# Block buffers cleared in pieces in the middle stretch, the ring freed earlier, and transposes between the table products

### What is the reference?

```python
x = x + L0_gnn(layernorm(x), src, dst, edge_weight)  # agg[dst] += x[src]*w; agg @ weight
x = x + L0_ffn(layernorm(x)[None])   # one gate for all tokens; two experts of 8, GELU
x = x + L1_gnn(layernorm(x), src, dst, edge_type_8)  # mean per (dst, type) @ W[type], + x @ W_root + bias, relu
x = x + L1_ffn(layernorm(x)[None])   # each token to its two best of 8 experts
```

### What was edited?

- The two block buffers are larger (75 pieces of 128 rows each, where they had 62 and 64) and are cleared inside the loop of the middle stage, three pieces of each per batch, ahead of the batch's table stores. The wait for them counts 50 transfers instead of 2.
- VectorE raises the ring semaphore right after the fifth chunk of the table is normed. A scratch row that lay in the ring's buffer now lies in the index buffer, and the index computation stands behind it.
- The transposes of the next batch's h0 on TensorE, and their copy on ScalarE, stand between the table products of the two tiles of a batch, not at the head of the next batch.

```diff
-    xbuf = [nc.dram_tensor(f"xbuf{n}", (SET_BLKS[n] * BLK, D), F32, kind="Internal").ap() for n in range(2)]
+    xbuf = [nc.dram_tensor(f"xbuf{n}", (NB * 3 * P, D), F32, kind="Internal").ap() for n in range(2)]
...
-            turn_of = first_use[0:1, 0:NB * TURNS].rearrange("p (b i) -> p b i", b=NB)
+            turn_of = idx1[0:1, 0:NB * TURNS].bitcast(F32).rearrange("p (b i) -> p b i", b=NB)
...
-            pool.wait_ge(s["xbuf_clear"], 32)
+            pool.wait_ge(s["xbuf_clear"], 32 * NB)
...
-            for n in range(2):
-                sp.dma_start(xbuf[n].rearrange("(a p) d -> a p d", p=P),
-                             x[NP - P:NP, :].unsqueeze(0).to_broadcast([2 * SET_BLKS[n], P, D])).then_inc(s["xbuf_clear"], 16)
...
             with sp.Fori(0, NB) as b:
+                for n in range(2):
+                    sp.dma_start(xbuf[n].rearrange("(a p) d -> a p d", p=P)[bass.ds(b * 3, 3), :, :],
+                                 x[NP - P:NP, :].unsqueeze(0).to_broadcast([3, P, D])).then_inc(s["xbuf_clear"], 16)
                 store_table(b)
...
@@ ScalarE; TensorE has the same split into transpose_h0 and first_products
-            def table_part(b):
+            def table_part(b, between=lambda: None):
...
                 for t in range(2):
+                    if t == 1:
+                        between()
...
+            transposed_h0(0)
             experts_part(0)
-            with act.Fori(1, NB) as b:
+            transposed_h0(1)
+            with act.Fori(1, NB - 1) as b:
                 experts_part(b)
-                table_part(b - 1)
+                table_part(b - 1, between=lambda: transposed_h0(b + 1))
+            experts_part(NB - 1)
+            table_part(NB - 2)
             table_part(NB - 1)
...
@@ VectorE
                     dve.drain().then_inc(s["table0_normed"], 1)
 
+            dve.drain().then_inc(seg[0]["added"], RINGS[0])
             dve.wait_ge(s["edges_in"], 80)
...
             for r in range(R):
...
                 v.tensor_scalar(hot[:, r % 2, :], types_flat, float(r), None, ALU.is_equal).then_inc(s["hot_ready"], 1)
-
-            dve.drain().then_inc(seg[0]["added"], RINGS[0])
```

More of the change, by code:

```diff
@@ L658, in _, with transposed_h0, experts_part @@
                                      ).then_inc(s["chosen_scaled"], 1)
-            def experts_part(b):
+            def transposed_h0(b):
                 act.wait_ge(s["h0T_ps"], b + 1)
                 nc.scalar.copy(h0T[:, :, :].rearrange("p k t -> p (k t)"), bank[0][:, :]).then_inc(s["h0T_sb"], 1)
+            def experts_part(b):
                 for u in range(4):
@@ L803, in _, with transpose_h0, first_products @@
             pe.wait_ge(s["chosen_scaled"], 2)
-            def first_products(b):
+            def transpose_h0(b):
                 pe.wait_ge(s["h0_ready"], b + 1)
                 transposes(bank[0], h0, s["h0T_ps"])
+            def first_products(b):
                 pe.wait_ge(s["h0T_sb"], b + 1)
@@ L835, in transpose_hn, with table_products @@
                 transposes(bank[0], hn, s["hnT_ps"])
-            def table_products(b):
+            def table_products(b, between=lambda: None):
                 pe.wait_ge(s["hnT_sb"], b + 1)
                 for t in range(2):
+                    if t == 1:
+                        between()
                     for r in range(4):
@@ L852, in table_products @@
                     mm.then_inc(s["root_ps"], 1)
+            transpose_h0(0)
             first_products(0)
             second_products(0)
-            with pe.Fori(1, NB) as b:
+            transpose_h0(1)
+            with pe.Fori(1, NB - 1) as b:
                 first_products(b)
@@ L860, in _ @@
                 second_products(b)
-                table_products(b - 1)
+                table_products(b - 1, between=lambda: transpose_h0(b + 1))
+            first_products(NB - 1)
+            transpose_hn(NB - 2)
+            second_products(NB - 1)
+            table_products(NB - 2)
             transpose_hn(NB - 1)
@@ L1000, in _ @@
                             lo_base.unsqueeze(2).to_broadcast([P, NG, 4]), ALU.subtract)
-            v.memset(idx1[:, NG * 4:], 0)
-            v.scalar_tensor_tensor(out=idx1[:, 0:NG * 4], in0=src_i[:, 0:NG * 4], scalar=float(R), in1=typ_i,
-                                   op0=ALU.mult, op1=ALU.add)
             dve.wait_ge(s["range_in"], 32)
@@ L1021, in _ @@
             v.memset(hsum[:, :], 0.0)
+            v.memset(idx1[:, NG * 4:], 0)
+            v.scalar_tensor_tensor(out=idx1[:, 0:NG * 4], in0=src_i[:, 0:NG * 4], scalar=float(R), in1=typ_i,
+                                   op0=ALU.mult, op1=ALU.add)
             for r in range(R):
```

### What did one profiled run look like?

How to read it: one execution, slowest core, us unless ns; L and a number is a source line. 1 busy time by engine, 2 the same in 40 slices (tenths; PEclk the granted TensorE clock), 3 DMA queues, 4 the chain that set the end, 5 groups by cost and what they waited for, 6 DMA issues and landing times.

```text
span 5643.8 us, 66880 instructions
## 1 busy us (share of the span) xinstructions
PE 3745.4 (66%) x14536; PEld 2727.8 (48%) x14537; DVE 1907.7 (34%) x5629; ACT 1461.3 (26%) x3485; POOL 3246.7 (58%) x3403
## 2 busy tenths in 40 slices
PE   0266666655666665999998666666666666568994
PEld 0144444443444443666665444444444444447884
DVE  5033333333333333232322344443444444440022
ACT  0144344444444343322222011111100000102331
POOL 3177777777777774000002777777777777774023
PEclk9687777778777777999999777787777778778997
DMA  7133333333333333111112333333333333337785
GB/s 258 70 102 103 103 102 103 102 103 102 104 104 103 102 103 100 45 71 63 67 67 86 110 110 110 110 111 110 110 108 110 110 111 111 110 107 257 240 274 191
DMA packets 319422, 657.83 MB, mean 117 GB/s; under 512 B 69803, under 2 KB 162477, under 8 KB 318998
## 3 DMA queue, kind: packets, MB, share of 16 engines
q0 software_dynamic: 160720, 440.09, 26.6%
q1 hardware_dynamic: 158530, 216.10, 11.4%
HBM read 557.81 MB, written 114.63 MB: 119 GB/s over the span
## 4 chain that ended last, share of the span: by engine, by line
PE 36%; POOL 31%; issue 15%; DVE 5%; DMA 4%; DVEq 3%; ACT 3%; another core or an unknown queue 2%; POOLq 1%; ACTq 0%; SPq 0%
POOL G L256 30%; PE bank L354 12%; PE bank L844 6%; PE bank L919 4%; PE bank L932 4%; PE bank L817 3%; PE bank L828 3%; DMA G<-table,idx_slot 3%; ACT G L275 1%; PE bank L763 1%; PE bank L348 1%; POOL xbuf L467 1%; POOL G L480 1%; PE bank L850 1%
## 5 line engine op out<-in xcount | busy, mean ns | idle before, releaser
L256 POOL DMA_INDIRECT G<-table,idx_slot x3136 | 3008.6, 959 | 1141.1 <-issue 978.7
L354 PE MATMUL bank<-G,S 128*128 128x264 f32 (+1 forms) x7040 | 2210.4, 473 | 1541.1 <-ACT G L275 837.9
L354 PEld LDWEIGHTS bank<-G,S 128*128 128x128 f32 x7040 | 1574.9, 234 | 2052.0 <-issue 1566.2
L305 DVE TENSOR_TENSOR acc<-acc,bank 128x264 f32 (+1 forms) x880 | 374.1, 425 | 1726.0 <-PE bank L354 1695.0
L275 ACT ACTIVATE G<-G,w_e 128x256 f32<-128x256 f32 x1568 | 666.6, 496 | 0.0
L292 DVE SCALAR_TENSOR_TENSOR S<-iota,dst_rel,bank 128x128 f32<-128x128 f32 x1568 | 441.0, 343 | 316.8 <-issue 291.9
L453 POOL TENSOR_TENSOR ln_rs<-ln_ve,minus_half 128x2 f32<-128x2 f32 x50 | 34.9, 698 | 804.3 <-DVE ln_ve L1169 804.3
L272 ACT COPY idx_slot<-idx 128x4 int32 x392 | 73.3, 193 | 1527.7 <-DMA G<-table,idx_slot 1514.4
L844 PE MATMUL bank<-Wrel,hnT 128*128 128x512 f32 x800 | 351.6, 592 | 0.7 <-ACT hnT L676 0.7
L272 ACT COPY idx_slot<-src_i 128x4 int32 x392 | 74.4, 190 | 915.3 <-DMA G<-table,idx_slot 914.7
L286 DVE TENSOR_TENSOR S<-iota,dst_rel 128x512 f32<-128x512 f32 x392 | 272.4, 695 | 64.3 <-issue 64.3
(11 more groups left out here) (205 smaller groups left out, 2365.2 us busy)
## 6 DMA issues: line engine op xcount, KB each, us to landing
table<-Y SPq DMA_DIRECT2D x200, 256.0 KB, 2.1
G<-table,idx_slot POOLq DMA_INDIRECT x3136, 2.8
wx<-in_W SPq DMA_DIRECT2D x65, 512.0 KB, 5.8
G<-in_W SPq DMA_DIRECT2D x63, 512.0 KB, 6.9
G<-xbuf SPq DMA_DIRECT2D x63, 256.0 KB, 6.3
ybuf<-S SPq DMA_DIRECT2D x63, 256.0 KB, 6.1
qh<-hot_dram SPq DMA_DIRECT2D x588, 16.0 KB
G<-in_b SPq DMA_DIRECT2D x63, 128.0 KB, 4.9
```

Source lines behind the costliest of these rows:

```text
L256: pool.indirect_dma_start(G[:, k, j, 0:D], None, table[:, :], bass.IndirectOffsetOnAxis(ap=idx_slot[:, k, j:j + 1], axis=0),).then_inc(gat ...
L305: return nc.vector.tensor_tensor(rows, rows, ps[:, 0:width], ALU.add)
L354: last = pe.matmul(ps[:, 0:width], S[:, slot, j, :], G[:, k, j, 0:width], start=(j == 0), stop=(j == 3))
```

### What were the times without the change?

| | us |
|---|---|
| median of 3 executions | 5646.59 (5642.42 to 5647.23) |
| the profiled execution's own time | 5645.68 |
| its span | 5643.8 |
| PE busy | 3745.4 (66%) |
| POOL busy (GpSimd) | 3246.7 (58%) |
| DVE busy (VectorE) | 1907.7 (34%) |
| ACT busy (ScalarE) | 1461.3 (26%) |
| indirect gathers, POOL, 3136 of them | 3008.6, 959 ns each |
| mean granted clock | 0.821 |

### Did it help?

The kernel now needs 2.7% less time.

The changed kernel took 5495.99 us (median of 4, 5491.52 to 5497.43) against 5646.48 us: a ratio of 0.9734, 95% interval 0.9717 to 0.975, about 150 us less. The profiled execution spans 5493.3 us against 5643.8 us.

What follows compares the result with a forecast made beforehand. GpSimd's issue of indirect loads was taken to bound the first gather stage, TensorE the middle stage. Clear 126, ring 17 less 3, and transposes 16 made 156 us off 5646.6, so 5490 us; range 5465 to 5525 us.

Steps and rivals of the forecast that it cites:

- the share of 0.18: First gather stage, 150 to 262 us: DMA share 0.18 to 0.20, about 3 of 16 engines, read as the clear hanging on few engines.
- The clear's term: First gather stage, 120 to 262 us: without the clear 92 missing loads return, 116 us plus about 10 for edges, 126 us.
- The ring's term: Start of first gather stage: ring freed at 51.25 us, first gather at 58 us, 17 us earlier, less 3 us.
- the 3 us: Start of first gather stage: taken off because VectorE still has masks and acc's clearing, mostly covered by a ring of 8 groups.
- The transposes' term: Middle stage: TensorE's 0.67 us wait for ScalarE's copy of h0 is hidden in 23 to 24 batches, 16 us.
- The pieces in the middle stage: Middle stage: the clear's 0.79 MB a batch, on three engines, should end before the next table store.
- the strongest way to slower: Middle stage: both clears' pieces on one engine delay table stores, giving back up to 220 us, 5710 us; slower 0.04.

### Why was the prediction right?

**The main cause.** Of the 150 us, about 120 us come from taking the clear of the block buffers out of the start of the first gather stage: the kernel before with that alone took 5523.6 against 5643.42 us. The clear cost so much because of its shape, not its bytes: the first buffer's clear, in 62 pieces, kept few DMA engines busy until 262 us (share 0.17 to 0.20 of 16), and the gathers waited behind it, four loads in 30 us where 24 are normal. The clears were issued just ahead of the first gather:

```profile
74.65 1.45 SPq L523 DMA_DIRECT2D xbuf<-in_x  x2
```

The same clear in 64 pieces, at the same place, was over before 150 us and the kernel took 5536.44 us, 107 us less. How the pieces were dealt to engines is not a row of the trace, but the load of SyncE's queue, which carries the clears, is (packets, MB, time of its packets as a share of 16 engines): first the kernel before from 120 to 262 us, then with 64 pieces from 76 to 145 us.

```profile
q1 hardware_dynamic: 114, 7.21, 11.7%
```

```profile
q1 hardware_dynamic: 300, 16.78, 72.0%
```

11.7% of 16 engines is 1.9 engines. The prediction took the share of 0.18, about 3 engines, for the clear's; the rest of it, 6.4%, was the gathers' own queue. The Trainium skill's page DMA: Bandwidth & Descriptors, section Why a DMA increments its semaphore by 16 and not by 1, says that the count of engines is the largest up to 16 that divides the slowest dimension, so 2 for 62 and 16 for 64. The traces agree with it: an estimate from the kernel before, 8.1 MB on two engines from 76 to 262 us, gives 22 GB/s for each (25 GB/s from 120 us on), and with 64 pieces DMA share was 0.98. That each gather needs the engines of the clear, and so waits for them, is the reading that fits; no run shows for a single gather which engines carried it.

**The clear's term.** It was put at 126 us, counted as loads missing from 120 to 262 us at 1.27 us each, with 10 us for the edges. With the clear moved and nothing else changed, the last gather of the stage came 127.9 us earlier. That is right in size and in mechanism. It was right too that nothing later hides it: from 300 to 400 us GpSimd started 79 loads in both kernels. By 300 us the changed kernel was 109 loads ahead (185 against 76), 138 us at 1.27 us each, and at the end of the stage 135.4 us.

**The ring's term was too large.** The step was: the first gather starts 17 us earlier, less 3 us, so 14 us. The first gather started 15.3 us earlier (60.0 us), near the forecast, but at the end of the stage the ring was worth 7.5 us (last gather at 2068.7 us, and 2076.2 us with the clear moved and the ring as it was; the transposes don't act in this stage). By the times it is worth still less: the changed kernel took 27.6 us less than the one with the clear alone moved, and the new order of the transposes alone gave 24.4 us, which leaves about 3 us. The step that was off is the 3 us taken for what the early loads run into: it looked at VectorE and the ring, and what was missed is on GpSimd itself. The timeline of the changed kernel, where GpSimd's loads now run beside VectorE's masks (L1044):

```profile
67.02 1.57 POOL L256 DMA_INDIRECT G<-table,idx_slot  x1 [0.30 <-issue]
67.50 0.98 DVE L1044 TENSOR_SCALAR inv_room<-inv_room 128x1568 bf16<-128x1568 int32 x1 [0.90 <-DMA hot_dram<-inv_room]
68.90 0.94 POOL L256 DMA_INDIRECT G<-table,idx_slot  x1 [0.30 <-issue]
...
70.10 0.98 DVE L1044 TENSOR_SCALAR inv_room<-inv_room 128x1568 bf16<-128x1568 int32 x1 [1.62 <-DMA hot_dram<-inv_room]
70.14 1.75 POOL L256 DMA_INDIRECT G<-table,idx_slot  x1 [0.31 <-issue]
...
79.42 11.06 DVE L1047 MEMSET acc<- 128x13200 f32 x1 [2.70 <-issue]
80.34 0.95 POOL L256 DMA_INDIRECT G<-table,idx_slot  x1 [0.30 <-issue]
```

A load that a mask overlaps takes 1.57 or 1.75 us here (1.12 to 1.75 us among the first ten), one that none overlaps 0.94 us. The very first load, beside VectorE's index computation from two inputs, took 2.46 us, where it took 1.18 us with nothing beside it. The first ten took 14.8 us in all, against 9.7 us with the clear alone moved: 5.1 us of the head start are spent there. That leaves 10 us, and by 300 us the changed kernel was 8 loads (185 against 177), or 10 us, ahead of the one with the clear alone moved. Between that and the 7.5 us at the end of the stage lie 2.5 us, less than the 4.1 us by which two traces of the same code differed there. The Trainium skill's page GPSIMD Engine Reference, section Specifications, says that GpSimd's SBUF interfaces are shared with VectorE, with contention when a VectorE instruction runs in a two-port mode or has two SBUF inputs. The trace agrees as far as it shows: the masks lengthen the loads, and the clearing of acc, which reads nothing, does not (0.95 us). Whether the masks, which have one input, run in a two-port mode is not shown by any run.

With the old clear left in place, the early ring alone gave 4.4 us (95% interval 0.6 to 11 us), and there too the first ten loads took 5.6 us longer. Whether it is worth less beside the old clear than without it, these numbers can't tell.

**The transposes' term was too small.** It was put at 16 us, the 0.67 us wait of TensorE for ScalarE's copy in 24 batches. The wait did go, but it is not all that goes. Alone, the new order gave 24.4 us, and a batch fell from 31.85 to 30.91 us: 0.94 us, or 22 us in 23 batches. Rows of the changed kernel show what the wait alone leaves out:

```profile
2330.03 0.60 PE L770 MATMUL bank<-ident,h 128*128 128x128 f32 x4
...
2330.46 7.03 PE L856 MATMUL bank<-Wrel,hnT 128*128 128x512 f32 x16
...
2338.19 7.07 PE L827 MATMUL bank<-h0T,wx 128*128 128x256 f32 x32
```

Between two products the transposes take 0.43 us until the next product starts. At the head of a batch it was about 1.28 us (2509.06 to 2510.34 us in the trace before), so 0.85 us go, not 0.67: the transposes are listed with 0.60 us each time, but the next product now starts 0.17 us before their end. The other 0.1 us is in the first expert products, whose 32 take 7.07 us without a wait before them and took 7.17 us behind it.

**The pieces in the middle stage.** It was forecast that they end before the next table store and cost nothing. That held in 24 of 25 batches: about 17 us of expert products lie between a clear and the next store (clear issued at 2339.06 us, store at 2355.90 us), DMA share was 0.00 from 2349 to 2355 us, and a batch still took 30.91 us. It failed in the last, which has no expert products ahead of its stores: there ScalarE waited 5.7 us for a store to land and TensorE 2.7 us, and the end of the middle stage took 37.1 us where it took 32.3 us before. With the clear alone moved it took 37.0 us and with the new order of the transposes alone 32.3 us, so the 4.8 us are the clear's. TensorE's wait is only 2.7 us of them; nearly all the rest comes from its clock. The eight table products before the wait, the eight behind it, and the stretch of the latter (start:end, length, busy us, clock, DMA, GB/s):

```profile
2903.23 3.60 PE L856 MATMUL bank<-Wrel,hnT 128*128 128x512 f32 x8
...
2909.57 5.40 PE L856 MATMUL bank<-Wrel,hnT 128*128 128x512 f32 x8 [2.74 <-ACT Y L685]
```

```profile
2908.00:2914.00 6.00, 4.43 (x7) 1.87 (x8) 0.00 (x0) 1.76 (x3) 0.00 (x0) 0.72 0.31 119
```

The granted clock was 1.00 until the wait, 0.50 (the lower of its two levels, 1.2 GHz) from 2910 to 2913 us behind it, and 1.00 again from 2914 us; so the products behind it took 1.8 us longer. In the kernel before, without that wait, it stayed at 1.00 through the last batch.

The danger named as the strongest way to slower, a clear long enough to hold up table stores, thus came true in one batch of 25 and cost 5 us, not 220. Its premise, all pieces on one engine at 36 to 43 us a batch, did not: in a steady batch the DMA engines were idle again 10 us after the clear's issue. Its sum was off as well: 36 to 43 us are 4 to 11 us over a batch of 31.9 us, not 7 to 9.

**The sum.** Forecast: 126 for the clear, 14 for the ring, 16 for the transposes, 0 for the pieces, 156 us, so 5490 us. Measured by the marks of the traces: 127.9 for the clear, 7.5 for the ring and 16.3 for the middle stage (21.6 in the steady batches, less 4.8 in the last and 0.5 in the first), 151.7 us, and 1 us given back later. Two terms were off by about 6 us each, one too large and one too small, and the last batch was missed; the time, 5496 us, lay in the range. The clear's term, four fifths of the sum, was right by its mechanism; that the other two misses cancel is luck.

### What carries over to other kernels?

- Where a page shows a slice in which the pacing engine starts far fewer instructions and DMA share is low but never zero, look for a transfer that hangs on few DMA engines, and look at the size of its slowest dimension before moving it: two more pieces of 128 rows gave 107 us here.
- What is gained by moving a transfer away is counted in the instructions that the pacing engine is missing beside it. In its new place, look for the shortest gap between it and the next transfer that an engine waits for, in the last turn of the loop as well as in a steady one.
- A head start of an engine is worth its full length only if it runs undisturbed: look at what else runs in those microseconds.
- A wait hidden or added is not all that a reordering changes: the products around it can start earlier or run at a lower clock, so compare whole turns of the loop.

### What did the runs show of the hardware?

- A DMA on a few engines holds back DMAs of another queue. While the 62-piece clear ran, GpSimd's gathers landed a median of 18.2 us after their issue (from 76 to 262 us), and up to 139.3 us; over the whole program the median is 2.8 us. With 64 pieces the median in the same stretch was 2.8 us and the longest 49.1 us:

```profile
DMA to landing us min/median/max: 3.7/18.2/139.3
```

```profile
DMA to landing us min/median/max: 2.7/2.8/49.1
```

- The first line is of the kernel before, the second of the one with 64 pieces, both from the view of line 256 in that stretch. The Trainium skill's page DMA: Bandwidth & Descriptors, section SWDGE vs HWDGE vs iDMA, says that each DMA engine takes turns between the queues that feed it. The trace agrees in that the gathers were slowed and not stopped.
- VectorE's int32 to bf16 mask of 128x1568 (0.98 us) lengthens a load's issue on GpSimd that it overlaps from 0.95 us to between 1.12 and 1.75 us; a clearing of 128x13200 f32 (11.06 us) leaves it at 0.95 us.
- After 2.7 us without work TensorE's granted clock was 0.50 for about 3 us in the changed kernel, and eight table products took 5.40 us in place of 3.60 us; with the clear alone moved the same pair of times was measured.
